# Variance from transposed tokens, a convolution tail in three banks, and longer runs of first and second expert layers in a metaformer block

## The diff under test

The variance of the first normalisation is found by `bn_stats` on VectorE from transposed tokens instead of a centring multiplication, a square and a sum on TensorE and ScalarE; the identity and the centring matrix are made on GpSimd and not loaded. ScalarE makes all four copies of RS, and a quarter of the copy of X into token order. The last head of the convolution writes V, K and Q to three banks, moved one by one. The high part of the second normalisation is written by VectorE straight from the product, and the low part by four fused instructions. The first six tiles of the first layers (before: four) use two banks. The spread of the gate weights of pair 0 goes in three pieces. The layers run in other groups. Core of the diff:

```diff
-            sp.dma_start(CST[:, C_IDENT:C_END], consts[:, C_IDENT:C_END]).then_inc(cst_in, 16)
+            sp.dma_start(CST[:, :], consts).then_inc(cst_in, 16)
...
+                parts = ((0, 1), (1, 2), (2, 4)) if s == 0 else ((0, 2), (2, 4))
...
+            pool.memset(IDT[:, :], 1.0).then_inc(ones_made, 1)
+            pool.wait_ge(ones_made, 1)
+            pool.affine_select(out=IDT[:, :], in_=IDT[:, :], pattern=[[1, 128]], compare_op=ALU.is_equal, fill=0.0,
+                               base=0, channel_multiplier=-1).then_inc(ident_made, 1)
...
-            for k in range(2):
-                act.wait_ge(centred, k + 1)
-                act.activation(pair_tokens(SQ, k), by_pixel(PS[:, CENTER_BANKS[k], :]), ACT.Square).then_inc(sq_ready, 1)
+            act.wait_ge(wqc_ready, 1)
+            act.activation(WQC[:, :], PS[:, WQC_BANK, 0:QKV], ACT.Copy).then_inc(wqc_copied, 1)
             copy_rs(0)
+            copy_rs(1)
             act.wait_ge(var_ready, 1)
-            act.activation(DEV1[:, :], PS[:, VAR_BANK, 0:16], ACT.Sqrt, bias=EPS1[:, :]).then_inc(dev1_ready, 1)
-            copy_rs(1)
+            act.activation(DEV1[:, :], VAR1[:, 3, :], ACT.Sqrt, bias=EPS1[:, :]).then_inc(dev1_ready, 1)
             copy_rs(2)
+            copy_rs(3)
...
+            def statistics(k):
+                for jp in (2 * k, 2 * k + 1):
+                    dve.wait_ge(tokens_up, jp + 1)
+                    for n in range(4):
+                        i = dve.bn_stats(STATS[:, 4 * jp + n, :], PS[:, STATS_BANKS[jp], C * n:C * n + C])
+                i.then_inc(stats_done, 1)
...
-            copy_rs(3)
...
+            def move_last(q):
+                dve.wait_ge(conv_ready, 10 - q)
+                dve.transpose(head(15)[:, q], PS[:, LAST_BANKS[q], 0:128].rearrange("p (y b) -> p b y", b=B))\
...
-                dve.tensor_tensor(XN[:, s % 2], XC2[:, s % 2],
-                                  SM[:, s, 1, :].unsqueeze(2).broadcast_to([128, TILES, C]), ALU.mult).then_inc(xn_ready, 1)
+                dve.tensor_tensor(XHL[:, s % 2, :, 0, :].bitcast(F32R), XC2[:, s % 2],
+                                  SM[:, s, 1, :].unsqueeze(2).broadcast_to([128, TILES, C]), ALU.mult).then_inc(hi_ready, 1)
 
             def low(s):
+                for t in range(TILES):
+                    i = dve.scalar_tensor_tensor(out=XHL[:, s % 2, t, 1, :].bitcast(F32R), in0=XC2[:, s % 2, t],
+                                                 scalar=SM[:, s, 1, t:t + 1], in1=XHL[:, s % 2, t, 0, :],
+                                                 op0=ALU.mult, op1=ALU.subtract)
...
-            for _ in range(WARM_UPS):
-                mm(WARM_BANK, (0, 128), WARM[:, :], WARM[:, :], True, True)
-
-            pe.wait_ge(centre_in, 16)
-            for k in range(2):
-                pe.wait_ge(x_in[k], 16)
-                mm(CENTER_BANKS[k], (0, 512), CEN, X[:, 512 * k:512 * k + 512], True, True).then_inc(centred, 1)
...
+            pe.wait_ge(ident_made, 1)
+            turn_tokens(0)
+            warm_up(1)
+            turn_tokens(1)
+            centre_weights()
             rs(0)
-            variance_of(0)
-            variance_of(1)
             rs(1)
             rs(2)
+            pe.wait_ge(wqc_copied, 1)
             rs(3)
-            pe.wait_ge(xp_ready, 2)
+            pe.wait_ge(stats_done, 2)
             qkv(0)
...
             num(3)
+            xt(0)
             proj(2)
-            xt(0)
             first_layer(0, 0)
+            attt(3)
+            first_layer(0, 1)
+            proj(3)
             xt(1)
-            first_layer(0, 1)
-            attt(3)
+            first_layer(0, 2)
             gate(0)
-            first_layer(0, 2)
             first_layer(0, 3)
-            proj(3)
+            xt(2)
             first_layer(0, 4)
             first_layer(0, 5)
-            xt(2)
             first_layer(0, 6)
...
-            for e in range(1, QUAD):
+            for e in (1, 2, 3):
                 first_layer(1, e)
-            for e in range(QUAD, E):
-                second_layer(0, e)
-            first_layer(1, 4)
+            for n in range(QUAD, E + 2):
+                second_layer(*divmod(n, E))
             tokens(1)
-            for e in range(5, E):
-                first_layer(1, e)
-            for e in range(QUAD):
+            for n in range(E + 4, 2 * E + 2):
+                first_layer(*divmod(n, E))
+            for e in range(2, E):
                 second_layer(1, e)
-            for s in (2, 3):
-                first_layer(s, 0)
-                first_layer(s, 1)
-                tokens(s)
-                first_layer(s, 2)
-                first_layer(s, 3)
-                for e in range(QUAD, E):
-                    second_layer(s - 1, e)
-                for e in range(QUAD, E):
-                    first_layer(s, e)
-                if s == 2:
-                    for e in range(QUAD):
-                        second_layer(s, e)
+            tokens(2)
+            for e in range(2, E):
+                first_layer(2, e)
             for e in range(E):
-                second_layer(PAIRS - 1, e)
+                second_layer(2, e)
+            tokens(3)
+            for e in range(E):
+                first_layer(3, e)
+            for e in range(E):
+                second_layer(3, e)
```

More of the change, by code:

```diff
@@ L87, in build @@
         X = sb("X", [128, 4 * N])
+        CEN = sb("CEN", [128, 128])
+        IDT = sb("IDT", [128, 128])
         CST = sb("CST", [128, C_END])
@@ L118, in build @@
         XP = sb("XP", [128, 4 * N])
-        SQ = sb("SQ", [128, 4 * N])
+        WY = sb("WY", [128, 2, N])
+        STATS = sb("STATS", [128, 16, 6])
+        VAR1 = sb("VAR1", [128, 4, 16])
         DEV1 = sb("DEV1", [128, 16])
@@ L183, in build @@
         SOFTMAX_PARTS = slice(0, OF_PART * TILES), slice(OF_PART * TILES, PAIRS * TILES)
-        CENTER_BANKS, WQC_BANK, VAR_BANK, WARM_BANK = (0, 1), 2, 6, 7
-        WARM_UPS = 6
+        STATS_BANKS, WQC_BANK, WARM_BANK = (0, 1, 6, 2), 7, 7
+        WARM_UPS = 8
         RS_BANKS = (3, 4, 5, 7)
@@ L192, in build @@
         CONV_RING = (5, 6, 7, 0)
-        LAST_Q_BANK = 1
+        LAST_BANKS = (1, 0, 2)
         CHAIN_BANK = (6, 0, 2, 4)
-        H_FEW, H_MANY, FEW = (6, 7), (0, 1, 6, 7), 4
-        Y_BANKS, LAST_Y_BANKS = (2, 3, 4), (2, 3, 4, 5, 0, 1, 6, 7)
+        H_FEW, H_MANY, FEW = (6, 7), (0, 1, 6, 7), 6
+        Y_BANKS, LAST_Y_BANKS = (2, 3, 4), (2, 3, 4, 5, 6, 7, 0, 1)
         TOKEN_BANK = 5
@@ L232, in build @@
         turned, wt_read, tokens_read, wt_out = sem("turned"), sem("wt_read"), sem("tokens_read"), sem("wt_out")
-        wb_in = [[sem(f"wb_in_{slot}{quad}") for quad in range(2)] for slot in range(2)]
+        wb_in = [[sem(f"wb_in_{slot}{ep}") for ep in range(E // 2)] for slot in range(2)]
         h_ready, gelu_done, w2_done, y_read = sem("h_ready"), sem("gelu_done"), sem("w2_done"), sem("y_read")
@@ L236, in build, with in_token_order, pixel @@
         v_chain = sem("v_chain")
[L238 to L244, removed]
+        def in_token_order(k, part):
+            pixels = slice(0, 3) if part == 0 else slice(3, 4)
+            return (XP[:, 512 * k:512 * k + 512].rearrange("p (r q t) -> p r q t", q=4, r=4)[:, pixels],
+                    X[:, 512 * k:512 * k + 512].rearrange("p (t q r) -> p r q t", q=4, r=4)[:, pixels])
+        def pixel(j, rows):
+            return XP[rows, 128 * j:128 * j + 128]
         def qkv_heads(j, h):
@@ L315, in spread_weights @@
                     sp.wait_ge(y_read, E * (s - 1))
-                for quad in range(2):
+                parts = ((0, 1), (1, 2), (2, 4)) if s == 0 else ((0, 2), (2, 4))
+                for first, last in parts:
                     for b in range(2):
[L318 to L321, removed]
+                        i = sp.dma_start(WB[C * b:C * b + C, s % 2, 2 * first:2 * last, :],
+                                         spread[s, E * b + 2 * first:E * b + 2 * last, :].unsqueeze(0)
+                                         .broadcast_to([C, 2 * (last - first), N]))
+                        i.then_inc(wb_in[s % 2][first], 16)
             def store(s):
@@ L339, in _ @@
             pool.memset(WARM[:, :], 0.0).then_inc(warm_set, 1)
+            pool.memset(IDT[:, :], 1.0).then_inc(ones_made, 1)
+            pool.wait_ge(ones_made, 1)
+            pool.affine_select(out=IDT[:, :], in_=IDT[:, :], pattern=[[1, 128]], compare_op=ALU.is_equal, fill=0.0,
+                               base=0, channel_multiplier=-1).then_inc(ident_made, 1)
+            pool.memset(CEN[:, :], 0.0).then_inc(ones_made, 1)
+            pool.wait_ge(ones_made, 2)
+            for h in range(2):
+                same = slice(C * h, C * h + C)
+                pool.memset(CEN[same, same], -1.0 / C).then_inc(ones_made, 1)
+            pool.wait_ge(ones_made, 4)
+            pool.affine_select(out=CEN[:, :], in_=CEN[:, :], pattern=[[1, 128]], compare_op=ALU.not_equal,
```

(186 more changed lines are left out.)

88 lines of the change are left out of this document (36 added, 52 removed).

## The program it belongs to

```python
x = x + conv_attention(ln_c(x))      # x: 8 x 64 x 16 x 16; ln_c over the 64 channels, eps 1e-6
#   qkv = 1x1 conv to 192; dw = 5x5 depthwise; pw = grouped 8x8; ms = [qkv, pw]: 16 heads of 8
#   relu linear attention: q (k^T [v, 1]), normalised; projection to 64; batch norm folded in
t = x as tokens (8 x 256 tokens of 64)
t = t + experts(ln_t(t))             # ln_t over the 64 channels, eps 1e-5
#   gate: 8 logits, the two largest, softmax of the two
#   out = sum over e of weight[e] * (gelu(t @ W1[e] + b1[e]) @ W2[e] + b2[e]), hidden width 256
```

## The kernel as it stood

| What | Before |
|---|---|
| median of 3 runs (lowest to highest) | 131.77 us (131.23 to 132.6) |
| the profiled execution: time, span | 131.66 us, 129.8 us |
| granted TensorE clock, mean | 0.995 |
| TensorE matmul, busy | 123.1 us (95%) |
| VectorE, busy | 81.9 us (63%) |
| ScalarE, busy | 85.8 us (66%) |
| GpSimd, busy | 27.7 us (21%) |
| chain that ended last: TensorE's share | 86% |

### Profiler output for the unedited kernel

One profiled execution on the slowest core, in us unless ns is written; L12 is line 12 of the kernel. 1 busy time (PEld: TensorE's weight loads), 2 busy tenths in 40 slices (PEclk: granted clock), 3 DMA queues, 4 the chain that ended last, 5 costly groups with the idle time before them and its releaser, 6 DMA issues.

```text
span 129.8 us, 2655 instructions
## 1 busy us (share of the span) xinstructions
PE 123.1 (95%) x922; PEld 98.2 (76%) x922; DVE 81.9 (63%) x242; ACT 85.8 (66%) x201; POOL 27.7 (21%) x29
## 2 busy tenths in 40 slices
PE   6999899999999999979999999989999999999980
PEld 7499799999998899867786785746666767666650
DVE  0418999999984987885586047991727245090551
ACT  3347999999972947258989497096491947829100
POOL 3004999800000000240460004000000000000681
PEclk9999999999999999999999999999999999999998
DMA  4889200000000000000000057009508600194001
GB/s 117 233 196 255 59 3 0 0 5 0 0 3 0 5 0 0 0 5 0 0 0 0 5 130 194 6 11 230 135 5 206 158 0 0 23 241 110 0 0 43
DMA packets 5062, 7.72 MB, mean 59 GB/s; under 512 B 1298, under 2 KB 3642, under 8 KB 5050
## 3 DMA queue, kind: packets, MB, share of 16 engines
q1 hardware_dynamic: 4672, 7.34, 22.8%
q10 hardware_dynamic: 378, 0.22, 0.6%
HBM read 6.97 MB, written 0.59 MB: 58 GB/s over the span
## 4 chain that ended last, share of the span: by engine, by line
PE 86%; DVE 3%; DMA 3%; POOL 2%; ACT 2%; issue 1%; POOLq 1%; DVEq 0%; ACTq 0%
PE PS L887 57%; PE PS L1096 19%; PE PS L988 3%; DMA CST<-in_consts_dram 3%; POOL XP L388 2%; DVE MS L608 2%; PE PS L994 1%; PE PS L1025 1%; PE PS L1011 1%; PE PS L947 1%; PE PS L1052 1%; PE PS L1055 1%; POOLq L79 1%; ACT KR L437 1%; ACT MS L515 1%
## 5 line engine op out<-in xcount | busy, mean ns | idle before, releaser
L515 ACT ACTIVATE MS<-PS,B 128x512 f32<-128x512 f32 x48 | 29.2, 681 | 12.0 <-PE PS L887 12.0
L807 DVE SCALAR_TENSOR_TENSOR SQ<-PS,B,BAND 128x256 f32<-128x256 f32 x32 | 14.4, 480 | 22.6 <-PE PS L1096 17.8
L887 PE MATMUL PS<-XS,W1H 128*128 128x512 f32 x64 | 27.0, 422 | 1.1 <-ACT XS L499 0.7
L887 PE MATMUL PS<-QP,BAND 128*128 128x120 f32 (+2 forms) x240 | 27.0, 275 | 0.2 <-DVE QP L639 0.2
L887 PEld LDWEIGHTS PS<-QP,BAND 128*128 128x128 f32 x240 | 26.9, 192 | 0.4 <-issue 0.4
L887 PE MATMUL PS<-XS,W1L 128*128 128x512 f32 x64 | 25.2, 395 | 0.0
L1096 PE MATMUL PS<-MS,W 128*64 128x256 f32 x192 | 22.3, 383 | 0.0
L1096 PEld LDWEIGHTS PS<-MS,W 128*64 128x64 f32 x192 | 13.2, 137 | 8.5 <-ACT MS L515 1.1
L887 PEld LDWEIGHTS PS<-XS,W1H 128*128 128x128 f32 x64 | 12.0, 187 | 7.5 <-issue 3.3
L426 ACT ACTIVATE BAND<-RS,PW 128x80 f32<-128x80 f32 x64 | 17.2, 429 | 0.0
L388 POOL TENSOR_TENSOR XP<-XP,SQ 128x256 f32<-128x256 f32 x7 | 5.1, 727 | 42.5 <-DVE SQ L807 41.7
(11 more groups left out here) (114 smaller groups left out, 163.9 us busy)
## 6 DMA issues: line engine op xcount, KB each, us to landing
BAND<-spread_dram SPq DMA_DIRECT2D x16, 256.0 KB, 4.7
W<-in_w_dram SPq DMA_DIRECT2D x3, 512.0 KB, 6.2
X<-in_x_dram SPq DMA_DIRECT2D x2, 256.0 KB, 3.4
out_dram<-XP SPq DMA_DIRECT2D x4, 128.0 KB, 2.3
VEC<-in_vectors_dram SPq DMA_DIRECT2D x1, 132.0 KB, 3.7
SELF<-in_select_dram ACTq DMA_DIRECT2D x1, 100.8 KB
WQ<-in_w_qkv_dram SPq DMA_DIRECT2D x2, 48.0 KB, 3.5
PW<-in_w_pw_dram SPq DMA_DIRECT2D x1, 96.0 KB, 3.0
```

The costliest lines, as they stand in the source:

```text
L515: act.activation(hidden(n), PS[:, h_bank(n), :], ACT.Gelu, bias=B1[:, k:k + 1]).then_inc(gelu_done, 1)
L807: dve.scalar_tensor_tensor(out=WY[:, e % 2, :], in0=PS[:, bank, at:end], scalar=B2[:, e:e + 1], in1=WB[:, s % 2, e, :], op0=ALU.add, op1=A ...
L887: return pe.matmul(PS[0:parts, bank, cols[0]:cols[1]], lhsT, rhs, start=start, stop=stop)
```

## Expected

TensorE, busy for 95% of the span, was taken as the bound; head -1.4, seam -0.3, middle +0.3, order +0.5 and -0.4 sum to -1.3 us, so 131.77 becomes about 130.4 us, range 128.6 to 132.0.

## Measured

The kernel now needs 2.8% less time.

The changed kernel takes 128.34 us (128.23 to 128.48, 4 runs), the kernel before 132.19 us over all its runs beside it (131.23 to 132.75); the ratio is 0.9717 with a 95% interval of 0.9652 to 0.9782, so 2.8% faster. The two profiled executions differ by 3.36 us (131.66 and 128.30), their spans by 3.2 us. With the head of before some executions take 2 to 4 us longer, at a lower mean granted clock; the ratio and the medians here are of the others.

The account below looks back on a forecast made before the run.

Parts of the forecast that it names:

- Head: Before the convolution: variance from statistics on transposed tokens lets scaling, and with it the convolution, start 1.4 us earlier.
- Seam behind the convolution: Behind the convolution, where TensorE waits for a move and two relus: moving V, K and Q singly saves about 0.3 us.
- Middle: Second normalisation to first layers: one hop less, but six tiles through two banks and pair 3's projection between; +0.3 us.
- The strongest way to slower: First layers of pairs 0 and 1 wait 3 us for two banks and centring; 133.2 us; slower by over 1%: 0.10.
- Order of the layers: First and second layers in longer runs: waits for GELU cost +0.5 us, fewer changes between layers give back about 0.4.
- End: Behind the last second layers: the sums there stay as they were, with no time gained or lost.

## Looking back

### Why the prediction missed: 131.77 to 130.4 us was forecast, 128.34 us measured

The main cause of the gain is the new head, which starts the convolution 1.47 us earlier in the traces (13.55 us instead of 15.02 us); with the head of before put back alone, the lowest of four times was 129.41 us, 1.07 us above the changed kernel. Next comes the middle with 0.74 us, then the order of the layers with 0.44 us. The forecast of -1.3 us against -3.2 us in the spans failed in the second and third.

- **Head, forecast -1.4 us: right in size, in part by luck.** The forecast let the scaling of the projections wait for the root and a copy of RS, and sped up both. The sixteen statistics took 2.19 us, 0.14 each where 0.17 was estimated, the copy of X ahead of them ended at 5.81 us and not near 5.4 us, and scaling started at 10.15 us. What the forecast did not see is that the old head waited for TensorE: its matmuls went on without a break from 4.02 to 11.55 us, the projections last, while the root was done at 10.49 us. By that chain a faster root would have gained next to nothing with TensorE's work as it was. The change takes centring and variance off TensorE too, and the projections start at 9.10 us instead of 10.60 us. For the same reason the old head hangs on the moment at which TensorE reaches its higher clock, as read from weight loads that go from 0.34 to 0.19 us. With the old head that step before 5 us gave a convolution at 14.58 us, after 5 us at 15.02 us, and near 7 us, in a kernel with extra matmuls that are subtracted, at an estimated 15.62 us; with its matrices made on GpSimd and the step before 4 us, at 14.05 us. With the new head the step near 7 us still gave 13.55 us, as the root there waits for VectorE's statistics almost as long as for TensorE and ScalarE: the variance was ready at 8.65 us, and the square root began at 8.79 us. That fits the narrow range of the changed kernel, 128.23 to 128.48 us.
- **Seam behind the convolution, forecast -0.3 us: right size, wrong reading.** The forecast took a move of 0.46 us and two relus of 0.73 us from the chain as TensorE's wait. TensorE was still at work on Q, to 42.04 us, in most of that time and idle for 0.28 us only; the stretch from the convolution to the first kv matmul got 0.28 us shorter.
- **Middle, forecast +0.3 us: the step that failed, by its sign.** It came out at -0.74 us. The forecast priced new waits (six tiles in two banks, the projection of pair 3 between first layers) and left out that the transposition of pair 0 now stands ahead of the projection of pair 2, though the wait it covers, 0.69 us for ScalarE's copy of XS, was in the trace. With just these two pieces put back in the old order the stretch from the first kv matmul to the first second layers took 26.66 us instead of 25.80 us and the kernel 129.36 us. The forecast also named the hop that is saved for the high and low parts and gave it no gain of its own; with the whole middle of before put back (129.51 us) the low part was done 0.89 us after TensorE had reached the two pieces, in the changed kernel 0.10 us before, so by the traces the new order needs it. The feared waits left TensorE 0.07 us of idle time from 42 to 69 us, where 0.98 us had been. The strongest way to slower, 3 us of waits for banks and centring, did not come.
- **Order of the layers, forecast +0.5 - 0.4 us: missed by 0.5 us.** The loss was sized well: a run of eight first layers takes 8.34 us where, before, two of four took 2 x 3.92 = 7.84 us. The gain was undersized. The old order let TensorE run into a wait for GELU behind the two copies of the gate's tokens (0.45 us idle ahead of the first layer at 85.89 us), which the forecast did not count. With the layers of pairs 1 to 3 put back in groups of four that wait returned, and the kernel took 128.50 us, 0.16 us more. So the longer runs themselves are worth 0.23 us in the trace and 0.16 us in time, little more than the range of either kernel's times allows to tell; the rest of the 0.44 us came with other parts.
- **End, forecast unchanged: right up to the last addition**, 7.78 us from the last second layers in both; the last store landed 0.27 us sooner, which no part of the change explains.

The parts sum to 3.20 us in the spans; the medians are further apart, 3.85 us, as times of the kernel before lie between 131.23 and 132.75 us and its profiled execution in the lower half.

### What to carry to other kernels

Where an engine is busy for 95%, the remaining waits are few and each has a name in the trace: go through them one by one and ask of every reordered pair of pieces which of these waits it now covers, before pricing new ones. The order of two pieces, once their inputs were ready in time, was worth more here (0.86 us in the traces) than all regrouping of the layers (0.23 us). And ask what the start hangs on: the head in which TensorE's first matmuls were the longest chain took from 129.0 us upwards in an otherwise changed kernel, up to 133.9 us, and the one that moved work from them to VectorE 128.23 to 128.48 us.

### What the runs showed of the hardware

TensorE's granted clock fell from 1.00 to 0.50 in a stretch in which the profile counts TensorE as busy throughout (2.00 of 2.00 us); before it fell the engine did matmuls of two columns, and it was back at 1.00 by the end of the projections, matmuls of 192 columns. A weight load of 128 x 128 took 192 ns ahead of the fall and 333 ns behind it. The Trainium skill's page "TensorE: Matmul & The Clock Gate", section "What's actually happening", says that throttled is the default and activity releases it, with 1.2 and 2.4 GHz as the two levels. The trace with the two-column matmuls agrees on the levels, 0.50 and 1.00; there a stretch counted as busy did not keep the clock up. In the first microseconds of every kernel here the loads also take about 330 ns, while the granted clock is given as 1.00; the durations of the loads fit the lower level where that column does not show it.
